# Windowed attention with routed experts on one core: keys of two units made earlier, routing later, sorted tiles turned between tiles

### What is the reference?

```python
xn = layernorm(x)                     # x: 4 batches x 512 tokens x 128, float32
q, k, v = heads(xn @ W.T)             # 16 heads of 8
a = softmax(where(|i - j| <= 128, q k^T * 8**-0.5, -inf))
s = (a v) @ Wo.T
e = argmax(xn @ centroids.T)          # one of 8 experts for each token
alpha = sigmoid(max(xn @ centroids.T))
h = relu((layernorm(xn) * ln_g[e] + ln_b[e]) @ w1[e].T + b1[e])     # 512 wide
f = xn + alpha * (h @ w2[e].T + b2[e])
out = x + s * silu(f)
```

### What was edited?

Keys of units 2 and 3 are projected between items 6 to 8 and no longer after item 12; the last batch is turned (`x_turn`) in step 0, affinity runs in step 1, and the projections of batch 1 move from steps 0 and 1 to steps 3 and 4. The jobs of step 2, with unit 1's row of maxima, run after the step's second score tile. Routing and sends come later, and the lead of the items over the steps grows from step 18 and no longer from step 10. In the feed-forward part only 8 of 23 sorted tiles are turned first; the others follow during the first ten tiles, which are written out and not looped. Working buffers move out of the memory that holds the sorted rows, and some clears and constants move between engines.

```diff
-    AFFINITY_AT = 3
-    ROUTE_AT = AFFINITY_AT + 2
-    PREFIX_AT = ROUTE_AT + 2
-    SEND_AT = ROUTE_AT + 7
+    ROUTE_AT = (7, 8, 9, 11, 12, 13, 14)
+    PREFIX_AT = 10
+    SEND_AT = 15
-    FIRST = ITEMS + 3
-    FILL = 5
+    FIRST = ITEMS + 4
+    SECOND_ROW_AT = 2
+    FILL = 8
...
-        return FIRST + PER_STEP * t + min(t, 5) + min(max(0, (t - 8) // 2), AHEAD - FIRST - 5)
+        return FIRST + PER_STEP * t + min(t, 4) + min(max(0, (t - FFN_AT // 2) // 2), AHEAD - FIRST - 4)
...
+        for at, kind in ((0, "x_turn"), (1, "affinity"), (6, "aff_turn")):
+            if t == at:
+                tasks.append((t, kind, 0))
-        if g == 0 and b + 1 < B and kt == (b > 0):
+        if t == 3 or g == 0 and 1 <= b < B - 1 and kt == b - 1:
             tasks.append((t, "k_proj", b + 1))
-        if g == 0 and b + 1 < B and kt == (2 if b > 0 or maxima_known(1) == 1 else 1):
+        if t == 4 or g == 0 and 1 <= b < B - 1 and kt == 2:
             tasks.append((t, "q_proj", b + 1))
...
-        stage1, stage2, hid = [], [], []
...
+        stage1 = [pool_ws[:, ST1 * par:ST1 * (par + 1)] for par in range(2)]
+        stage2 = [raw(qhl.rearrange("p a s -> p (a s)"))[:, 0:ST2], gtmp.rearrange("p a s -> p (a s)")[:, 0:ST2]]
+        hid = [raw(khl[:, par, :]) for par in range(2)]
...
@@ TensorE, feed-forward part
-                for n in range(TURNS):
...
+                turn_z(0)
+                turn_z(1)
                 for t in range(FFN_AT - LAG, FFN_AT):
                     weighted(t)
                 hidden(0, 0)
-                hidden(1, 1)
-                pe.wait_ge(zT_dve, TURNS // 2)
-                output(0, 0)
-                hidden(2, 0)
-                output(1, 1)
-                with pe.Fori(1, NS // 2) as i:
+                pe.wait_ge(misc_empty, emptied("o_turn", FFN_AT // QT - 2))
+                turn_z(2)
+                pe.wait_ge(*scaled(7))
+                for j in range(UNROLLED):
+                    hidden(j + 1, (j + 1) % 2)
+                    output(j, j % 2)
+                    if j == 0:
+                        pe.wait_ge(pv_copied, FFN_AT // QT)
+                        turn_z(3)
...
+                with pe.Fori(UNROLLED // 2, NS // 2) as i:
                     hidden(2 * i + 1, 1)
...
+                score(FFN_AT, 0)
+                maxima_item(first_item(FFN_AT))
                 output(NS - 1, (NS - 1) % 2)
-                pe.wait_ge(y_copied, NS)
...
@@ TensorE, opening
+            maxima_item(6)
+            pe.wait_ge(v_done, 1)
+            direct_k(bank(0), 2)
+            maxima_item(7)
+            pe.wait_ge(xnT_done, 2)
+            direct_k(bank(1), 3)
+            maxima_item(8)
+            turn_x(2)
+            for n in range(9, ITEMS):
                 maxima_item(n)
-                for _ in range(FILL):
...
+                keep_busy()
             pe.wait_ge(qd_lo[1], 1)
             task("max_t", 0)
-            turn_x(2)
-            maxima_item(ITEMS)
-            pe.wait_ge(v_done, 1)
-            direct_k(bank(0), 2)
-            maxima_item(ITEMS + 1)
-            turn_x(3)
-            pe.wait_ge(xnT_done, 3)
-            direct_k(bank(1), 3)
-            for n in range(ITEMS + 2, first_item(0)):
+            for n in range(ITEMS, first_item(0)):
                 maxima_item(n)
+                keep_busy()
...
-                    if j == 3:
+                    if j == (1 if t == SECOND_ROW_AT else 3):
...
@@ VectorE, opening
-            nc.vector.memset(vp[:], 2.0).then_inc(vp_set, 1)
...
-            dve.wait_ge(xnT_full, 1)
-            nc.vector.tensor_copy(xnT[:, 0:S], bank(0)).then_inc(xnT_done, 1)
...
-            first_moments(3)
             maxima(7)
             direct_q_low(1, bank(7))
             for n in range(8, ITEMS):
                 maxima(n)
+            direct_k_low(2, bank(0))
+            direct_k_low(3, bank(1))
+            first_moments(3)
+            maxima(ITEMS)
             low_part(0, 0, bank(2)).then_inc(lo_done, 1)
-            maxima(ITEMS)
-            direct_k_low(2, bank(0))
-            maxima(ITEMS + 1)
-            direct_k_low(3, bank(1))
...
@@ ScalarE, opening
-            clear_q(1)
-            clear_q(2)
+            clear_q(1, 0, 1)
+            turned_x(0)
...
             turned_x(1)
+            direct_k_high(2, bank(0))
+            direct_k_high(3, bank(1))
+            turned_x(2)
             direct_q_heads(1, range(4))
             task("max_t", 0)
             place_m(0)
-            turned_x(2)
-            direct_k_high(2, bank(0))
-            turned_x(3)
-            direct_k_high(3, bank(1))
+            for part in range(2):
+                clear_q(2, part, 4)
```

More of the change, by code:

```diff
@@ L70, in build @@
     FFN_AT = STEPS // 2
-    AFFINITY_AT = 3
-    ROUTE_AT = AFFINITY_AT + 2
-    PREFIX_AT = ROUTE_AT + 2
-    SEND_AT = ROUTE_AT + 7
+    ROUTE_AT = (7, 8, 9, 11, 12, 13, 14)
+    PREFIX_AT = 10
+    SEND_AT = 15
     FIRST_O_TURN = 8
-    VALUES_AT = (6, 10, 12)
-    NORMS_AT = 1
+    VALUES_AT = (7, 12, 14)
+    NORMS_AT = 3
     TABLES_AT = 17
-    SENDS = (2, 1, 1, 2)
-    SENT_AT = SEND_AT + 10
+    SENDS = (2, 2, 2, 1)
+    SENT_AT = SEND_AT + 8
     EARLY_WEIGHTS = 4
@@ L143, in build @@
             tasks.append((t, "o_turn", u - 1))
-        if kt == 1 and g == 1 and 1 <= b < B:
+        if kt == (2 if b == 1 else 1) and g == 1 and 1 <= b < B:
             tasks.append((t, "on_turn", b - 1))
@@ L148, in build @@
     TURNS = (NS + 3) // 4
+    TURN_BANK = (4, 5, 7, 6, 7, 6)
+    UNROLLED = 10
     assert TURNS == 6 and len({t for t, _, _ in tasks if t >= 0}) == len(tasks) - 1
@@ L164, in sem, with raw @@
             return ctx.enter_context(nc.semaphore(name))
+        def raw(ap):
+            return ap.bitcast(F32)
         ident = sb("ident", [P, P])
@@ L199, in build @@
         mhalf = sb("mhalf", [P, NT])
-        pool_ws = sb("pool_ws", [P, 2 * ST1 + 2 * ST2 + 2 * F])
+        pool_ws = sb("pool_ws", [P, NS * ROW])
         zs = pool_ws[:, 0:NS * ROW].rearrange("p (j r) -> p j r", r=ROW)
-        o = 0
-        stage1, stage2, hid = [], [], []
[L205 to L213, removed]
+        stage1 = [pool_ws[:, ST1 * par:ST1 * (par + 1)] for par in range(2)]
+        stage2 = [raw(qhl.rearrange("p a s -> p (a s)"))[:, 0:ST2], gtmp.rearrange("p a s -> p (a s)")[:, 0:ST2]]
+        hid = [raw(khl[:, par, :]) for par in range(2)]
         zT = sb("zT", [P, NS * P])
@@ L258, in build @@
         vp_set = sem("vp_set")
-        qst_zero = sem("qst_zero")
+        qst_zero = [sem(f"qst_zero{pair}") for pair in (1, 2)]
         kst_ones = sem("kst_ones")
@@ L348, in half_tiles, with scaled @@
             return slice(QT // 2 * h, QT // 2 * (h + 1))
+        def scaled(j):
+            n = j // 4
+            return (zT_act if n % 2 else zT_dve), 4 * (n // 2) + j % 4 + 1
         def gate_at(b):
@@ L541, in maxima_item @@
                         pe.wait_ge(*k_placed_in(b))
+                if n == first_item(FFN_AT) + 1:
+                    pe.wait_ge(y_copied, NS)
                 if n >= RINGS:
@@ L592, in task @@
                 dst = bank(MISC)
+                if kind == "x_turn":
+                    turn_x(B - 1)
+                    return
                 if kind == "max_t":
@@ L597, in task @@
                     pe.wait_ge(small_in, 16)
+                    pe.wait_ge(xnT_done, B - 1)
                     for b in range(B):
@@ L631, in hidden @@
             def hidden(j, par):
-                if isinstance(j, int) and j <= 2:
-                    pe.wait_ge(zT_dve, j + 1)
-                    pe.wait_ge(zT_act, j + 1)
+                if isinstance(j, int):
+                    pe.wait_ge(*scaled(j))
                 pe.wait_ge(w1_staged, j + 1)
@@ L654, in output, with turn_z @@
                 mm.then_inc(y_full, 1)
+            def turn_z(n):
+                for c in range(4 * n, min(4 * n + 4, NS)):
+                    mm = nc.tensor.transpose(ps[:, TURN_BANK[n], P * (c % 4):P * (c % 4) + P], zs[:, c, 0:D], ident[:])
+                mm.then_inc(z_turned, 1)
             def feed_forward():
@@ L666, in feed_forward @@
                 hidden(0, 0)
-                hidden(1, 1)
-                pe.wait_ge(zT_dve, TURNS // 2)
-                output(0, 0)
-                hidden(2, 0)
-                output(1, 1)
-                with pe.Fori(1, NS // 2) as i:
+                pe.wait_ge(misc_empty, emptied("o_turn", FFN_AT // QT - 2))
[7 more added lines that the diff above has]
+                        turn_z(3)
+                    if j == 5:
+                        pe.wait_ge(*scaled(11))
+                        turn_z(4)
+                    if j == 6:
+                        pe.wait_ge(*scaled(15))
+                        turn_z(5)
+                pe.wait_ge(*scaled(19))
+                pe.wait_ge(*scaled(NS - 1))
+                with pe.Fori(UNROLLED // 2, NS // 2) as i:
                     hidden(2 * i + 1, 1)
@@ L698, in _, with keep_busy @@
```

(157 more changed lines are left out.)

36 lines of the change are left out of this document (12 added, 24 removed).

### Where does the old version spend its time?

One profiled execution on the slowest core, in us unless ns is written; L12 is line 12 of the kernel. 1 busy time (PEld: TensorE's weight loads), 2 busy tenths in 40 slices (PEclk: granted clock), 3 DMA queues, 4 the chain that ended last, 5 costly groups with the idle time before them and its releaser, 6 DMA issues.

```text
span 243.5 us, 5488 instructions
## 1 busy us (share of the span) xinstructions
PE 225.0 (92%) x1749; PEld 160.6 (66%) x1749; DVE 167.0 (69%) x430; ACT 177.1 (73%) x446; POOL 138.4 (57%) x186
## 2 busy tenths in 40 slices
PE   7897887979999999999989999988999999999983
PEld 7465364746766556666789999985667566675532
DVE  7778567887977896666776776766775776663413
ACT  8854467976786857868777767768787787788861
POOL 6897943331458888644135546464545946873640
PEclk9999799997999999999999999999999999999998
DMA  6910000989491495691001111116722110104101
GB/s 192 361 47 22 23 0 5 136 94 191 87 283 30 90 136 125 217 229 29 0 13 43 32 43 32 32 46 182 158 70 55 28 44 5 43 11 125 43 0 46
DMA packets 31510, 20.41 MB, mean 84 GB/s; under 512 B 13072, under 2 KB 28560, under 8 KB 31488
## 3 DMA queue, kind: packets, MB, share of 16 engines
q1 hardware_dynamic: 29728, 17.43, 30.7%
q0 software_dynamic: 1248, 2.57, 3.6%
q10 hardware_dynamic: 512, 0.13, 0.3%
HBM read 9.74 MB, written 5.13 MB: 61 GB/s over the span
## 4 chain that ended last, share of the span: by engine, by line
PE 70%; ACT 10%; DVE 9%; issue 5%; DMA 2%; ACTq 1%; DVEq 1%; POOL 1%
PE ps L568 15%; PE ps L583 13%; PE ps L545 10%; PE ps L652 8%; PE ps L640 7%; ACT probs L1104 5%; DVE mneg L794 3%; PE ps L509 3%; PE ps L618 3%; PE ps L682 3%; ACT oT L1113 3%; DMA qst<-mT 2%; PE ps L505 2%; PE ps L521 1%; PE ps L662 1%
## 5 line engine op out<-in xcount | busy, mean ns | idle before, releaser
L1104 ACT ACTIVATE probs<-ps 128x256 f32<-128x256 f32 (+1 forms) x256 | 99.8, 449 | 36.0 <-PE ps L568 33.8
L794 DVE TENSOR_REDUCE mneg<-ps 128x1 f32<-128x320 f32 (+1 forms) x192 | 91.1, 528 | 33.9 <-PE ps L545 32.5
L568 PE MATMUL ps<-qst,kst 97*128 97x256 f32 (+1 forms) x256 | 89.3, 366 | 3.6 <-DMA qst<-mT 1.2
L568 PEld LDWEIGHTS ps<-qst,kst 97*128 97x128 f32 x256 | 47.7, 191 | 40.7 <-ACT probs L1104 25.0
L545 PE MATMUL ps<-kst,qst 96*128 96x320 f32 (+2 forms) x256 | 64.7, 304 | 1.2 <-DVE mneg L794 0.9
L1289 POOL TENSOR_SCALAR_AFFINE_SELECT probs<-probs 128x512 f32<-128x512 f32 x48 | 31.0, 646 | 44.8 <-ACT probs L1104 44.4
L545 PEld LDWEIGHTS ps<-kst,qst 96*128 96x128 f32 x256 | 45.2, 194 | 7.2 <-DVE mneg L794 3.3
L583 PE MATMUL ps<-probs,vp 128*32 128x256 f32 (+1 forms) x512 | 47.8, 448 | 0.7 <-ACT oT L1113 0.5
L1295 POOL TENSOR_SCALAR_AFFINE_SELECT probs<-probs 128x512 f32<-128x512 f32 x48 | 31.2, 649 | 17.0 <-ACT probs L1104 16.9
L1300 POOL DMA_INDIRECT f_dram<-ysb,dest x23 | 22.1, 959 | 26.0 <-DVE ysb L902 26.0
L652 PE MATMUL ps<-pool_ws 128*128 128x128 f32 x184 | 24.5, 276 | 1.1 <-DVE zT L917 0.8
(11 more groups left out here) (139 smaller groups left out, 226.3 us busy)
## 6 DMA issues: line engine op xcount, KB each, us to landing
wall<-in_w_ffn_dram SPq DMA_DIRECT2D x8, 514.0 KB
qst<-qhl SPq DMA_DIRECT2D x84, 32.0 KB
kst<-khl SPq DMA_DIRECT2D x9, 256.0 KB, 5.8
xn<-in_x_dram SPq DMA_DIRECT2D x8, 256.0 KB, 3.0
z_dram<-pool_ws SPq DMA_DIRECT2D x1, 1483.5 KB, 11.2
pool_ws<-z_dram SPq DMA_DIRECT2D x1, 1483.5 KB, 7.5
zrow<-f_dram SPq DMA_DIRECT2D x4, 256.0 KB, 4.6
wall<-in_b_dram SPq DMA_DIRECT2D x1, 512.0 KB
```

The source lines that it names most:

```text
L568: nc.tensor.matmul(ps[:, st_bank(n), 0:P * (hi - lo)], kst[0:97, b % 2, g, P * kt:P * (kt + 1)], qst[0:97, u % QRING, P // QB * lo:P // QB ...
L794: nc.vector.tensor_reduce(dst, src, AX.X, ALU.max, negate=True).then_inc(s_max, 1)
L1104: nc.scalar.activation(probs[:, t % RING, j, 0:P * (hi - lo)], ps[:, st_bank(n), 0:P * (hi - lo)], ACT.Exp, scale=SCALE).then_inc(exp_done, 1)
```

### How long did it take before?

| What | Value |
|---|---|
| Time, median of 3 runs (lowest, highest) | 248.23 us (245.39, 249.48) |
| Profiled execution: its own time, span | 245.24 us, 243.5 us |
| TensorE busy, VectorE, ScalarE, GpSimd | 225.0, 167.0, 177.1, 138.4 us |
| Granted TensorE clock, mean | 0.983 |
| Exponentials (L1104) | 256 of 449 ns |
| Maxima (L794) | 192 of 528 ns |
| Feed-forward, ScalarE: half of a ReLU (L1159, two per tile), copy of w2 (L1167) | 364 ns, 737 ns |
| TensorE waiting for the row of maxima (L568 <- DMA qst<-mT) | 1.2 us, once |

### What was predicted before the run?

TensorE was taken to set the pace almost everywhere after the opening, so only its waits could shrink: 3.7 + 1.0 + 1.5 + 0.4 = 6.6 us gained, giving 241.6 us, range 237 to 246.

### Did it help?

Slower: a run takes 1.6% more time than it did.

The kernel became slower: 251.0 us as the median against 248.06 us, a ratio of 1.0156 (95% interval 1.0115 to 1.0196). The profiled execution of the changed kernel took 249.78 us with a span of 248.0 us, against 245.24 and 243.5.

A forecast was written before the change was run, and what follows sets the result against it.

The forecast's parts named there:

- The opening: Before step 0: keys of unit 3 come earlier, so step 0 starts near 26 and not 29.79 us; about 3.7 us gained.
- The gain that the forecast looked for on ScalarE: Opening: ScalarE's copies of unit 1's query heads, started at 20.89 us, wait on VectorE and can start about 0.8 us earlier.
- moving the last batch's moments behind the items was a gain: Opening, VectorE: the last batch's moments (0.88 + 0.38 us), ahead of the remaining maxima, move behind; part of the 3.7 us.
- The transfers: Unit 2's row of maxima, 6.06 us to land, stalled TensorE 1.2 us; key and query transfers start earlier; 0.5 us gained.
- The way to a slower kernel named in the prediction: Placements delay rows of units 1 and 2 some 4 us, turned tiles stall TensorE; near 254 us; slower by over 2%: 0.04.
- Projections moved out of steps 0 and 1: Steps 0 and 1: the projections that leave them were counted as another 0.5 us gained.
- The feed-forward part: TensorE's 1.97 us without work before the first output: about 1.5 us goes with eight tiles turned first; tail perhaps 0.4 us.
- That the turned tiles would fit in: Feed-forward tiles: ScalarE halves and weight copy make 1.46 us against TensorE's 1.79; one turned tile more makes 1.82, losing almost nothing.

### Why was the prediction wrong?

**The main cause.** The change moved the key and query projections of the second batch from steps 0 and 1 to steps 3 and 4 and let the turn of the last batch into step 0, and with that it made two waits of TensorE. One: the turn (transposition) in step 0 waited 1.8 us for rows that GpSimd had normalized only at 30.4 us, because their moments (mean and variance) had been moved back on VectorE. Two: the big clear of the sorted rows (1,483.5 KB) slid 3.9 us with the placement of keys and queries and fell on the row of maxima of unit 3, which took 6.7 us to land and held up step 12 for 2.5 us. About 3.5 us at half clock followed each wait; but the kernel before had two such stretches too, elsewhere, so the waits and not the clock are what is new. With only the clear moved ahead the ratio to the kernel before fell from 1.0156 to 1.0004; with only the moments put back to 0.9999; with both to 0.9893, 243.33 us. With the two projections back in steps 0 and 1, both waits went as well: 245.84 us.

**The opening: forecast 3.7 us gained, measured nothing.** The forecast looked for the start of step 0 and put it near 26 us; it began at 27.25 us against 29.79, so that estimate was 1.3 us too hopeful but had the right sign. The sign was partly luck, by a term that the forecast did not have: the kernel before ran the last key projections of its opening at half clock. Its timeline shows two like sets of six products, the first at the lower level:

```profile
24.18 1.94 PE L509 MATMUL ps<-xnT,wqk 128*32 128x512 f32 x6
27.28 1.09 PE L509 MATMUL ps<-xnT,wqk 128*32 128x512 f32 x6
```

The clock was 0.50 from 23.5 to 26.8 us before and 1.00 there after the change, worth some 1.7 us of the 2.5, an estimate from that stretch; why the clock held is not shown. The gain that the forecast looked for on ScalarE did not come: its copies of unit 1's query heads were to start 0.8 us earlier and started at 20.93 us against 20.89. What failed is the reading that moving the last batch's moments behind the items was a gain. They take 1.26 us on VectorE, but a chain hangs on them: 0.24 + 1.04 us for the root and 3.14 us for the normalization on GpSimd, then the turn, which the change had put into step 0. The new order had them start at 24.42 us, so the turn could not begin before 30.51. That the moments go last and that the turn stands in step 0 both stood in the diff; the forecast followed each engine's list and not the data across engines. With the moments put back step 0 ended at 29.51 us and not at 32.23: those 2.7 us were the opening's gain, the clock's share included.

**The transfers: forecast 0.5 us gained, measured 3.7 us lost in step 12.** The forecast said that the placements would start earlier. This step failed too; they started later: queries of the second batch at 47.29 us against 43.36, since their projection had moved by three steps. The clear follows in the same queue. The way to a slower kernel named in the prediction, rows of maxima of units 1 and 2 that land some 4 us late behind the placements, had the right kind of delay but the wrong row and the wrong transfer: the clear hit unit 3. Unit 2's row, which had cost 1.2 us and a stretch at half clock before, held up nothing, though it still took 5.0 us to land (step 8 gained 2.2 us on the kernel before). Unit 3's row is 8 KB and landed in 2.3 us with the clear moved ahead, with the transfers of queries still around it.

The row is issued from ScalarE's queue and the clear from SyncE's, which did not help it. The Trainium skill's page "DMA: Bandwidth & Descriptors", section "Issuing engines are not separate DMA queues", says that transfers from all issuing engines run on the same 16 engines and interleave. The trace agrees: 6.7 us for the row with the clear in flight against 2.3 us without it.

**Projections moved out of steps 0 and 1: forecast 0.5 us gained.** Nothing of it shows: the waits of TensorE moved and did not shrink. Before, it waited 0.6 us for the low part of the keys and 1.5 us for a maximum in steps 1 and 2. In the changed kernel it waits 1.4 us in step 2 for ScalarE's copy of the affinity, which stands behind a clear of query buffers that the change put there, then 0.3 us for the low part of the keys and 0.7 us for a maximum. With the moments put back, so that step 0 ended 2.62 us ahead of the kernel before, the lead was 1.14 us at the end of step 7.

**Steps 13 to 24: nothing forecast, 1.8 us lost.** The items' lead over the steps grows later, so unit 5's row is sent behind the keys of the third batch. With the lead grown early again and those keys projected a step later that wait of 0.9 us went, but the time did not change (ratio 0.9888 against 0.9893 with only the clear and the moments mended): the step after waited 1.1 us for a mask on GpSimd, queued behind the scattered sends of nearly 1 us each. Which part of the 1.8 us belongs to the later sends alone was not tried.

**The feed-forward part: forecast 1.9 us, measured 0.84 us.** The sign was right and the term mis-sized. The forecast took the 1.97 us between two pieces of TensorE in the chain as time without work. The chain only left TensorE there to follow VectorE, from half of a ReLU to the turned tiles. The timeline of the kernel before shows what TensorE did in between:

```profile
119.61 2.36 PE L640 MATMUL ps<-zT,pool_ws 128*128 128x128 f32 x16
122.75 1.16 PE L652 MATMUL ps<-pool_ws 128*128 128x128 f32 x8 [0.78 <-DVE zT L917]
```

The second tile's hidden layer filled it to 121.97 us; the wait was 0.78 us. That the turned tiles would fit in was right: in the chain of the changed kernel the pairs of 0.89 + 0.89 us run on, with the turns of 0.44 us between them, and the one break is where the written-out tiles end and the loop begins (timeline):

```profile
144.75 1.15 PE L641 MATMUL ps<-zT,pool_ws 128*128 x8 [0.41 <-ACT khl L1189]
```

**The sum.** Forecast: 6.6 us gained. Measured: 3.9 us lost (1.56% of 248). Mending the two waits gains 6.5 us back, which puts the kernel 2.6 us ahead (ratio 0.9893): two waits that the change made itself took more than all that it gained. Part of these 2.6 us may be a higher granted clock, 1.00 in runs of 242.8 to 243.5 us; at 0.989 and 0.990 that kernel took 243.9 and 244.0 us, the kernel before 245.2 in its one run at 0.989. What is left at equal clock is not settled by so few runs.

### What carries over to other kernels?

When a job moves to another step, follow its inputs back through every engine, and follow what is queued behind its outputs: a placement that starts 4 us later drags every transfer behind it in the queue along. A small transfer on which a step hangs must be checked against each large one in flight at its new time, whichever engine issues it. A gap between two pieces of one engine in the chain of waits is no idle time; the engine's own timeline or waits tell that.

### What did the runs show of the hardware?

TensorE's clock fell behind short waits: to 0.52 of full speed (2.4 GHz full, 1.2 the lower level) for about 3.5 us behind waits of 1.8 and 2.5 us in the changed kernel, and in the kernel before to 0.57 from 53.8 to 56.6 us behind one of 1.2 us. In the opening of the kernel before it fell to 0.50 from 23.5 to 26.8 us behind waits of 0.6, 0.4 and 0.7 us. The drop is not certain: with the moments put back, the wait of 1.5 us for unit 3's row left the clock at 1.00 from 63 to 66 us. At 0.52, 3.5 us do the work of 1.8, an estimate from these windows of 1.7 us lost per wait, nearly as much as the wait itself.

Issuing transfers is not free either: the twelve of 32 KB for the queries take 0.69 to 0.73 us each on SyncE's queue, 8.78 us together, and the last of them landed 3.39 us after its issue began, when TensorE had already waited 0.9 us for it. With the clear moved ahead the issuing took as long per transfer, but that wait was gone, so the clear had its part in it.
